# Gated expert stages: one gate for two blocks, results buffered by parity, block results copied by ScalarE, moments left out of the last stage

**Trace summary.** How to read it: one execution, slowest core, us unless ns; L and a number is a source line. 1 busy time by engine, 2 the same in 40 slices (tenths; PEclk the granted TensorE clock), 3 DMA queues, 4 the chain that set the end, 5 groups by cost and what they waited for, 6 DMA issues and landing times. The chain is left out here.

```text
span 4144.4 us, 109734 instructions
## 1 busy us (share of the span) xinstructions
PE 3770.9 (91%) x33934; PEld 2826.2 (68%) x33934; DVE 2866.6 (69%) x10766; ACT 2394.6 (58%) x6488; POOL 1298.4 (31%) x1705
## 2 busy tenths in 40 slices
PE   4999998889988799999999997879999999999887
PEld 3666665767766688888888883437777777777543
DVE  6999998678877455555555557976666666666798
ACT  4999998422223455555555552227766777777422
POOL 2222222333333433333333332104433434344211
PEclk8999999999989899999999999999999999999999
DMA  5444444000000211111111120000000000000000
GB/s 108 41 40 39 39 39 38 3 9 0 0 3 6 29 24 22 22 23 22 22 22 22 22 22 16 0 22 2 1 1 1 1 1 1 1 0 1 14 18 18
DMA packets 137032, 74.02 MB, mean 18 GB/s; under 512 B 10896, under 2 KB 135216, under 8 KB 136368
## 3 DMA queue, kind: packets, MB, share of 16 engines
q1 hardware_dynamic: 136880, 72.44, 14.1%
HBM read 14.74 MB, written 4.19 MB: 5 GB/s over the span
## 5 line engine op out<-in xcount | busy, mean ns | idle before, releaser
L685 POOL TENSOR_SCALAR c_prob<-c_prob,c_share 128x128 f32<-128x128 f32 (+1 forms) x1032 | 427.1, 425 | 686.6 <-DVE c_share L809 685.0
L1979 ACT ACTIVATE r_prob<-banks,r_nmax 128x256 f32<-128x256 f32 x1028 | 406.7, 477 | 407.3 <-DVE r_nmax L2065 354.5
L2065 DVE TENSOR_REDUCE r_nmax<-banks 128x2 f32<-128x512 f32 x514 | 331.0, 686 | 415.7 <-PE banks L2194 415.7
L2186 PE MATMUL banks<-r_kt,r_spread 128*128 128x256 f32 x2064 | 491.8, 381 | 15.7 <-DMA r_stack<-r_parts 15.7
L379 ACT ACTIVATE a_prob<-a_sc,a_nmax 128x256 f32<-128x256 f32 x1026 | 450.8, 505 | 45.2 <-DVE a_nmax L451 41.6
L730 ACT ACTIVATE c_prob<-c_sc,c_nmax 128x128 f32<-128x128 f32 (+1 forms) x1038 | 458.7, 449 | 1.5 <-DVE c_nmax L799 1.5
L451 DVE CUSTOM_DVE_ANT_0 a_sc<-banks,a_bias 128x256 f32<-128x256 f32 x1028 | 387.8, 417 | 66.4 <-PE banks L551 54.3
L2186 PEld LDWEIGHTS banks<-r_kt,r_spread 128*128 128x128 f32 x2064 | 374.5, 192 | 57.1 <-issue 16.4
L799 DVE CUSTOM_DVE_ANT_0 c_sc<-banks,c_mask 128x128 f32<-128x128 f32 (+1 forms) x1040 | 308.5, 351 | 126.5 <-ACT c_prob L730 56.2
L561 PE MATMUL banks<-ident,a_prob 128*128 128x128 f32 x2048 | 314.5, 276 | 28.1 <-ACT a_pt L388 17.9
L1191 DVE SCALAR_TENSOR_TENSOR g_fresh<-banks,g_weight,g_fresh 128x128 f32<-128x128 f32 x1024 | 311.6, 341 | 4.6 <-PE banks L1072 0.9
(11 more groups left out here) (287 smaller groups left out, 8099.6 us busy)
## 6 DMA issues: line engine op xcount, KB each, us to landing
a_stack<-a_parts SPq DMA_DIRECT2D x408, 64.0 KB
r_stack<-r_parts SPq DMA_DIRECT2D x408, 64.0 KB
x_stream<-in_x SPq DMA_DIRECT2D x8, 512.0 KB, 7.2
a_bias<-in_a_bias SPq DMA_DIRECT2D x4, 1024.0 KB, 8.7
out<-x_stream SPq DMA_DIRECT2D x16, 256.0 KB, 2.3
g_w<-in_g_w SPq DMA_DIRECT2D x2, 512.0 KB
f_w<-in_f_w SPq DMA_DIRECT2D x4, 128.0 KB
g_w_in<-in_g_in SPq DMA_DIRECT2D x2, 256.0 KB
```

What stands on the lines that cost most here:

```text
L685: ins = nc.gpsimd.tensor_scalar(prob[:, at, span], prob[:, at, span], 0.0, share[:, at, t:t + 1], ALU.add, ALU.mult)
L1979: ins = nc.scalar.activation(prob[:, s % 4, i, :], ps_s[:, s % 4, i * SEQ:(i + 1) * SEQ], ACT.Exp, bias=nmax[:, s % 4, i:i + 1], scale=-1.0)
L2065: nc.vector.tensor_reduce(nmax[:, s % 4, :], ps_s[:, s % 4].rearrange("p (i k) -> p i k", i=2), AX.X, ALU.min).then_inc(m_done, 1)
L2186: nc.tensor.matmul(ps_s[:, s % 4, i * SEQ:(i + 1) * SEQ], spread[:, u, q0:q0 + UQ].rearrange("p q h t -> p (q h t)"), kt[:, u, :], start=i ...
```

**Starting point.**

- median of 3 runs (lowest, highest): 4146.4 us (4144.25, 4149.9)
- the profiled execution, its own time: 4146.18 us
- its span: 4144.4 us
- granted TensorE clock, mean: 0.976
- TensorE, VectorE, ScalarE, GpSimd busy: 91%, 69%, 58%, 31% of the span
- last gated expert stage: about 3870 us to the end

**Computes.**

```python
def _L1_ffn_ref(x, w_shared_in, w_shared_out, w1_shared, w2, w_gate, gate_bias):
    B, T, C, H, E, K = (4, 128, 128, 128, 8, 2)
    def _swiglu(x):
        a, b = jnp.split(x, 2, axis=-1)
        return jax.nn.silu(a) * b
    fx = x.reshape(S, Cx)
    shared_out = _swiglu(fx @ w_shared_in) @ w_shared_out
    logits = fx @ w_gate + gate_bias
    probs = jax.nn.softmax(logits, axis=-1)
    top_val, top_idx = jax.lax.top_k(probs, K)
    wdense = jnp.zeros((S, E), probs.dtype).at[jnp.arange(S)[:, None], top_idx].add(top_val)
    hid = _swiglu(fx @ w1_shared)
    routed_out = jnp.zeros_like(shared_out)
    for e in range(E):
        routed_out = routed_out + wdense[:, e:e + 1] * (hid @ w2[e])
    return (shared_out + routed_out).reshape(Bx, Tx, Cx)
```

**Patch.** In both gated expert stages:

- The gate (softmax and the choice of two experts) is worked out for two blocks at once, on tiles of 8 by 8 columns in place of 4 by 8, in odd blocks alone. The bias is added to each block's logits as they leave PSUM. Logits run two blocks ahead in place of one, and the transposition of block n+2 stands first in TensorE's unit, its logits after the first routed group.
- `fresh` has two buffers by the block's parity. ScalarE, no longer VectorE, copies it to `x_stream`.
- Moments: in the sixth stage those of both blocks of a pair are taken in the even block; in the eighth they are not taken.
- VectorE no longer waits for its last add at the end of each routed group. It waits for it before the next group on the same tiles, and at the block's end.
- The order of ScalarE's work is written out for a pair of blocks, with one Exp in it.

```diff
+        TWO = 2 * BT
-        logit, prob, left, cand, pick1, pick2 = (sb(n, [P, BT, NE]) for n in ("logit", "prob", "left", "cand", "pick1", "pick2"))
-        weight = sb("weight", [P, 2, BT, NE])
-        fresh, summed, added, add, measure, close = updater(c, ctx, tag, BT)
+        logit, prob, left, cand, pick1, pick2 = (
+            sb(n, [P, TWO, NE]) for n in ("logit", "prob", "left", "cand", "pick1", "pick2"))
+        weight = sb("weight", [P, TWO, NE])
+        fresh, stats, fresh_moments = sb("fresh", [P, 2, BT, D]), sb("stats", [P, BT, 6]), sb("fresh_moments", [P, BT, 2])
...
             transpose_x(1)
+            logits(1, 1)
             hidden(0, 0, 1)
 
             def unit(n, u):
+                transpose_x(n + 2)
                 shared(n, u)
                 routed(n, u, 0)
-                logits(n + 1, 1 - u)
+                logits(n + 2, u)
+                hidden(n + 1, 1 - u, 0)
                 routed(n, u, 1)
-                hidden(n + 1, 1 - u, 0)
                 routed(n, u, 2)
-                transpose_x(n + 2)
                 hidden(n + 1, 1 - u, 1)
                 routed(n, u, 3)
...
+            def copy_x(n, u):
+                act.wait_ge(r_final, n + 1)
+                nc.scalar.activation(c["x"][:, bass.ds(n * BT, BT), :], fresh[:, u], ACT.Copy).then_inc(added, 1)
...
+            def pair_of_units(pair):
+                n = pair * 2
+                copy_xt(n + 2, 0)
+                if later(pair):
+                    copy_x(n - 1, 1)
+                silu(n + 1, 0)
+                silu(n + 1, 1)
+                copy_xt(n + 3, 1)
+                copy_x(n, 0)
+                silu(n + 2, 0)
+                exp(pair + 1)
+                silu(n + 2, 1)
...
+            def add_bias(pair, u):
+                dve.wait_ge(logit_ps, pair * 2 + u + 1)
+                nc.vector.tensor_tensor(logit[:, u * BT:(u + 1) * BT, :], ps_logit, gbias[:, :, :], ALU.add).then_inc(logit_sb, 1)
...
             def add_routed(n, u, k, step, settle, between=None):
                 dve.wait_ge(r_ps, n * 4 + k + 1)
+                if k == 0:
+                    dve.wait_ge(summed, n + 1)
+                elif k % 2:
+                    dve.wait_ge(r_used, n * 4 + k)
...
-                        if not last:
+                        if not last and (e or t):
                             settle(but=1)
-                dve.wait_ge(r_used, n * 4 + k + 1)
...
+            def unit(n, u, pair):
+                step, settle, steps = chain(dve, dve_chain, n * STEPS)
+                g_step, g_settle, g_steps = chain(dve, gate_chain, (pair + 1) * GATE)
+                add_shared(n, u)
+                if out_dram is None and u == 0 and later(n):
+                    measure(n - 1, 1)
                 add_routed(n, u, 0, step, settle)
-                gate_front(n + 1, g_step, g_settle)
+                add_bias(pair + 1, u)
+                if u:
+                    gate_front(pair + 1, g_step, g_settle)
+                multiply(n + 1, 1 - u, 0)
                 add_routed(n, u, 1, step, settle)
-                multiply(n + 1, 1 - u, 0)
-                add_routed(n, u, 2, step, settle, lambda i: gate_back(n + 1, 1 - u, i, g_step, g_settle))
+                add_routed(n, u, 2, step, settle, (lambda i: gate_back(pair + 1, i, g_step, g_settle)) if u else None)
                 multiply(n + 1, 1 - u, 1)
-                add_routed(n, u, 3, step, settle, lambda i: gate_back(n + 1, 1 - u, 8 + i, g_step, g_settle))
-                for part in range(3):
-                    measure(dve, n, step, settle, part)
+                add_routed(n, u, 3, step, settle, (lambda i: gate_back(pair + 1, 8 + i, g_step, g_settle) if i < 7 else None) if u else None)
+                dve.wait_ge(r_used, n * 4 + 4)
+                dve.sem_inc(r_final, 1)
+                if u:
+                    gate_back(pair + 1, 15, g_step, g_settle)
+                if u == 0 and out_dram is None:
+                    measure(n, 0)
+                if u:
+                    dve.wait_ge(weighed, pair + 2)
```

More of the change, by code:

```diff
@@ L999, in gated_expert_stage @@
         hid = sb("hid", [P, 2, 2, BTOK])
-        logit, prob, left, cand, pick1, pick2 = (sb(n, [P, BT, NE]) for n in ("logit", "prob", "left", "cand", "pick1", "pick2"))
-        weight = sb("weight", [P, 2, BT, NE])
-        peak, total = sb("peak", [P, BT]), sb("total", [P, BT])
-        fresh, summed, added, add, measure, close = updater(c, ctx, tag, BT)
+        logit, prob, left, cand, pick1, pick2 = (
+            sb(n, [P, TWO, NE]) for n in ("logit", "prob", "left", "cand", "pick1", "pick2"))
+        weight = sb("weight", [P, TWO, NE])
+        peak, total = sb("peak", [P, TWO]), sb("total", [P, TWO])
+        fresh, stats, fresh_moments = sb("fresh", [P, 2, BT, D]), sb("stats", [P, BT, 6]), sb("fresh_moments", [P, BT, 2])
         ps_xt, ps_ab, ps_r, ps_so = c["psum"][:, 0], c["psum"][:, 1:3], c["psum"][:, 3:7], c["psum"][:, 7]
         ps_logit = ps_xt[:, 0:BT * NE].rearrange("p (t e) -> p t e", e=NE)
-        weights, stored, rstd_done, centred, dve_chain, gate_chain = (
-            sem(n) for n in ("weights", "stored", "rstd_done", "centred", "dve_chain", "gate_chain"))
+        weights, stored, rstd_done, centred, dve_chain, gate_chain, summed, added, measured, r_final, passed, stat_chain = (
+            sem(n) for n in ("weights", "stored", "rstd_done", "centred", "dve_chain", "gate_chain", "summed", "added", "measured",
+                             "r_final", "passed", "stat_chain"))
         xh_done, xt_ps, xt_sb, logit_ps, logit_sb, exp_in, exp_out, ab_ps, gate_sb, hid_done, so_ps, r_ps, r_used, weighed = (
@@ L1121, in silu, with exp @@
                 nc.scalar.activation(gate[:, k, :], ps_ab[:, 0], ACT.Silu).then_inc(gate_sb, 1)
-            def exp(n):
-                act.wait_ge(exp_in, n + 1)
+            def exp(pair):
+                act.wait_ge(exp_in, pair + 1)
+                if later(pair):
+                    act.wait_ge(weighed, pair)
                 nc.scalar.activation(prob[:, :, :], logit[:, :, :], ACT.Exp).then_inc(exp_out, 1)
[L1127 to L1131, removed]
-            copy_xt(0, 0)
-            ahead(0, 0)
-            each_pair(act, blocks, lambda n, u: ahead(n + 1, 1 - u))
+            def copy_x(n, u):
+                act.wait_ge(r_final, n + 1)
+                nc.scalar.activation(c["x"][:, bass.ds(n * BT, BT), :], fresh[:, u], ACT.Copy).then_inc(added, 1)
+            copy_xt(0, 0)
+            silu(0, 0)
+            copy_xt(1, 1)
+            silu(0, 1)
+            exp(0)
+            def pair_of_units(pair):
+                n = pair * 2
+                copy_xt(n + 2, 0)
+                if later(pair):
+                    copy_x(n - 1, 1)
[6 more added lines that the diff above has]
+                silu(n + 2, 1)
+            pair_of_units(0)
+            with act.Fori(1, blocks // 2) as pair:
+                pair_of_units(pair)
+            copy_x(blocks - 1, 1)
         @block.vector
@@ L1140, in _ @@
             dve.sem_inc(rstd_done, 1)
-            wide = lambda t: t.rearrange("p (a o) -> p a o", o=1).broadcast_to([P, BT, NE])
+            wide = lambda one: one[:, :].rearrange("p (a o) -> p a o", o=1).broadcast_to([P, TWO, NE])
+            every = lambda row: row[:, 0:1, :].broadcast_to([P, TWO, NE])
             def multiply(n, u, k):
@@ L1147, in multiply @@
                 nc.vector.tensor_tensor(hid[:, u, k, :], gate[:, k, :], ps_ab[:, 1], ALU.mult).then_inc(hid_done, 1)
[L1149 to L1155, removed]
@@ L1157, in gate_back, with gate_front @@
-            def gate_back(n, u, i, g_step, g_settle):
-                if i == 0:
-                    dve.wait_ge(exp_out, n + 1)
-                    g_step(nc.vector.tensor_reduce(total[:, :], prob[:, :, :], AX.X, ALU.add))
+            def add_bias(pair, u):
+                dve.wait_ge(logit_ps, pair * 2 + u + 1)
+                nc.vector.tensor_tensor(logit[:, u * BT:(u + 1) * BT, :], ps_logit, gbias[:, :, :], ALU.add).then_inc(logit_sb, 1)
+            def gate_front(pair, step, settle):
+                dve.wait_ge(logit_sb, pair * 2 + 2)
+                step(nc.vector.tensor_reduce(peak[:, :], logit[:, :, :], AX.X, ALU.max))
+                settle()
+                nc.vector.tensor_tensor(logit[:, :, :], logit[:, :, :], wide(peak), ALU.subtract).then_inc(exp_in, 1)
@@ new lines, in gate_pick @@
+            def gate_pick(i, picked, values, step):
+                if i == 0:
+                    step(nc.vector.tensor_reduce(peak[:, :], values[:, :, :], AX.X, ALU.max))
+                elif i == 1:
+                    step(nc.vector.tensor_tensor(cand[:, :, :], values[:, :, :], wide(peak), ALU.is_equal))
+                elif i == 2:
+                    step(nc.vector.tensor_tensor(cand[:, :, :], cand[:, :, :], every(order), ALU.mult))
+                elif i == 3:
```

(86 more changed lines are left out.)

**Predicted.** VectorE was taken to bound the gated expert stages, with TensorE bounding the eighth's even blocks after the change; 25 us (sixth) + 35 (eighth) - 4 (longer starts) = 56 us less, so 4090 us, range 4070 to 4112.

**After the run.** Faster: a run takes 0.79% less time than it did.

The kernel went from 4147.34 us (4144.25 to 4149.9, 4 runs) to 4114.3 us (4112.97 to 4117.26, 4 runs): a ratio of 0.9921, 95% interval 0.9909 to 0.9933, 33 us less. Forecast were 4090 us, 4070 to 4112: the right way, too much of it.

The account below looks back on a forecast made before the run.

Parts of the forecast that it names:

- The sum: Whole kernel: 25 us from the sixth stage plus 35 from the eighth, less 4, is 56 us, so 4090 us.
- the longer start: Start of each gated expert stage: a gate that needs two blocks' logits takes back 2 us per stage.
- VectorE as the bound: Gated expert stages: VectorE bounds, busy 208.3 of 225 us, against TensorE's 186.9 at full clock.
- TensorE would then carry the even block and VectorE the odd one: Eighth stage: TensorE's 13.1 us bounds the even block, VectorE's about 14 the odd: 27.1 per pair, 4.4 saved.
- In the sixth stage all this is on the bounding engine: 31.5 to 28.4, eight pairs, 25 us: Sixth stage: all 3.1 us that leave VectorE per pair shorten the pair, 25 us over eight pairs.
- The term for that work: VectorE, per pair: one gate, two copies to x_stream and dropped waits leave, together 3.1 us.
- the gate's wider tiles: Gate steps on VectorE: the wider tiles give back an estimated 0.6 us per pair.
- a slow multiplication: Gate on VectorE: counted with the front steps in putting one gate at 2.0 us.
- The rival, ScalarE's order: ScalarE's copy ahead of the next Silu delays adds, 140 us more, about 4230 us; held unlikely, chance of slower 0.03.

**Why the direction was right and the size was not.**

**Main cause of the measured 33 us.** Taking the moments out of the eighth stage. With them put back alone the kernel took 4134.5 us against 4114.3, so they are 20 us of it; everything else in the change together gave 14 us (4148.4 to 4134.5). The eighth stage as a whole fell from 277.2 to 247.2 us, a pair of its blocks from 31.5 to 27.1 us. The 20 us hold against moments ahead of the first routed adds, where they are dear: pairs with them there took 30.4 us where TensorE's clock fell and 28.7 us where it stayed up. Against moments one routed group later the gain would be about 12 us, an estimate from 1.7 us less in each of the five slow pairs of that run; no run shows it.

**The sum.** Forecast were 56 us less: 23 from the sixth stage and 33 from the eighth, each with 2 us taken off for the longer start. The sixth gave 6.8 us, the eighth 30.0, and the other stages took 3.6 us more. Most of what is missing lies in the sixth. Of the 3 us missing in the eighth, 1.7 us are one pair of blocks that took 28.8 us and not 27.1.

**VectorE as the bound: right.** It was busy 208.3 of 225 us in the eighth stage, and the time followed when its work was taken away. The estimate that TensorE would then carry the even block and VectorE the odd one, 27.1 us per pair, was met as a number, with luck in it (see below). So were the longer starts, put at 2 us for each stage: from the last add of the layer ahead to the first of the stage they grew by 2.4 us (28.7 to 31.1, sixth) and 2.8 us (24.0 to 26.8, eighth).

**The step that failed: "In the sixth stage all this is on the bounding engine: 31.5 to 28.4, eight pairs, 25 us".** The pair took 30.5 us, and the whole stage gave 6.8 us. The forecast took 3.1 us of VectorE's work out of each pair and counted all of it as time saved. The term for that work was nearly right: VectorE needs 28.8 us per pair, as measured where it does not wait for matmuls. That VectorE stays the only bound was wrong. What was missed is where the moments were put. In each even block VectorE takes those of the block before, 1.7 us, ahead of the adds that free TensorE's first set of banks (PSUM memory that a group of matmuls fills). TensorE stood idle 2.83 us in place of 1.6 us before the change, the granted clock then averaged 0.59 for 3 us, four matmul passes took 3.26 us in place of 1.88, and VectorE waited 1.6 us for them. Two runs show it. With those moments taken one routed group later, and nothing else changed, the pair took 28.8 us and the kernel 4101.4 us. With the moments left where they were, and TensorE given useless matmuls in its gap, the pair also took 28.8 us and the kernel 4104.4 us. The second parts the two possible reasons: the useful matmuls resumed just as late as in the changed kernel (4.56 us after the block's first add in both), so the wait by itself was harmless and the lower clock cost the 1.7 us per pair, 10 to 13 us in the kernel.

The Trainium skill, "TensorE: Matmul & The Clock Gate", section "What's actually happening", says that the array's clock is gated by recent activity and has two levels, 1.2 and 2.4 GHz. The trace agrees: the granted clock was 1.00 before the idle time and 0.59 on average for the 3.1 us behind it, a stretch that holds some of either level.

**A smaller miss: the gate's wider tiles.** Their cost was estimated at 0.6 us per pair. The steps themselves grew as thought, with a pitch of 0.39 us after 0.36. But the gate now runs in odd blocks alone, with both of GpSimd's norm instructions of that block beside it, and one step of 0.21 us took 0.96 us and another 0.64 us in the eighth stage. The kernel before had one such step in each block, 0.48 us where it takes 0.19 undisturbed, and the forecast named it as a slow multiplication. What it did not see is that the loss per pair would grow, from 0.6 to 1.2 us. With GpSimd's norm moved to another time these steps took 0.21 us and a pair of the eighth stage 25.95 us in place of 27.1. The pair forecast at 27.1 us was therefore met partly by luck: it holds 1.2 us of slowed steps, most of which were not in the sum. Over the whole kernel that run took 4109.5 us, since in the sixth stage the moved norm slowed other steps instead: one of the moments' from 0.17 to 0.82 us and one of the gate's from 0.22 to 0.74.

The Trainium skill, "SBUF — State Buffer", section "Who interferes with whom", says that a VectorE instruction with both inputs in SBUF contends with a GpSimd instruction that reads SBUF, and that the later one waits for the other's end. The trace agrees: the step of 0.96 us began 0.16 us after GpSimd's and ended 0.08 us after it, while the adds, which read PSUM, kept their 0.34 us beside it.

**The rival, ScalarE's order: it did not come about.** The fear was that ScalarE, which works in order, would copy a finished block ahead of the next Silu and so add 140 us. VectorE waited 0.70 us for a Silu in the sixth stage's slow pairs, behind slow matmuls, and 0.2 us per pair for it in the eighth. The 0.72 us of idle time ahead of a pair's first add are put down to ScalarE's copy by the profile, but by the program this add waits only for the copy of the block two before, long done. The kernel before, in which VectorE made the copies, idled 0.65 us at the same place, where the next turn of the loop begins.

**What stays open.** The stages that the change doesn't touch took 3.6 us more in the changed kernel's trace. The causal attention between the two gated stages took 1025.1 us before (first to last add) and 1027.6 to 1029.7 us in the changed kernel and its four variants. No run was made to find out why. Nor is it shown why the clock falls after one wait and not after another of the same length. In the eighth stage of the changed kernel TensorE waited 1.87 us once, its next four passes took 3.25 us and the pair 28.8 us. At the same place, after the same wait, the kernel with the useless matmuls (all of them in the sixth stage) took 1.98 us for them and 27.1 us for the pair.

**What to carry to other kernels.**

When work is only moved within an engine's order, look at what the next instruction releases: 1.7 us of VectorE work cost 1.7 us more per pair ahead of the adds that free TensorE's banks than behind them. A wait of TensorE that the schedule could absorb can still be paid for if its clock falls afterwards, so look at TensorE's longest gap as well as at the sums of the engines. Drop first what nobody reads: the last stage's moments were most of the gain, the more so for the place in which they would have stood.

**What the runs showed of the hardware.**

- Useless matmuls made the kernel faster. TensorE got 32 matmul instructions more (33982 against 33950), and the kernel took 4104.4 us in place of 4114.3.
- A gap of the same length did not always lower the clock. After waits of 2.75 us in one stage of one run the clock around them was 0.76 once and 1.00 another time, and the pairs took 30.4 and 28.7 us. After a wait of 1.87 us at the same place in two kernels, four passes took 3.25 us in one and 1.98 us in the other. After the waits of 1.83 us and less that the traces show in the middle of the gated stages, four passes took 1.98 us.
- A GpSimd instruction of 1.04 us held a VectorE step of 0.21 us for 0.96 us where both of its inputs lay in SBUF. A step with one input, the last of the moments, was held too: 0.82 us in place of 0.17. The adds, which read PSUM, kept their 0.34 us.
